# GpSimd's gathers held to three units ahead of VectorE, with five row buffers, in a two-layer graph kernel

**Trace summary.** One profiled execution on the slowest core, in us unless ns is written; L12 is line 12 of the kernel. 1 busy time (PEld: TensorE's weight loads), 2 busy tenths in 40 slices (PEclk: granted clock), 3 DMA queues, 4 the chain that ended last, 5 costly groups with the idle time before them and its releaser, 6 DMA issues. The chain is left out here.

```text
span 7975.1 us, 123543 instructions
## 1 busy us (share of the span) xinstructions
PE 6654.3 (83%) x30415; PEld 3497.9 (44%) x30415; DVE 5806.8 (73%) x14833; ACT 2766.9 (35%) x7059; POOL 5947.6 (75%) x6282
## 2 busy tenths in 40 slices
PE   7776667666776676767689999999999999999998
PEld 3333333333333333333345555555555555555555
DVE  5444444444444444444489999999999999999999
ACT  1111111111111111111155555555555555555554
POOL 6777777777777777777677777777777777777775
PEclk8878888888888888888799999999999999999998
DMA  2111111111111111111133333333333333333332
GB/s 33 16 16 16 16 16 16 16 16 16 16 16 16 16 16 16 16 16 16 38 76 67 64 64 69 64 66 67 64 69 64 64 68 64 64 68 64 64 68 53
DMA packets 640939, 333.85 MB, mean 42 GB/s; under 512 B 522497, under 2 KB 573244, under 8 KB 640622
## 3 DMA queue, kind: packets, MB, share of 16 engines
q0 software_dynamic: 200800, 205.61, 13.8%
q1 hardware_dynamic: 440120, 128.01, 9.5%
HBM read 326.70 MB, written 6.45 MB: 42 GB/s over the span
## 5 line engine op out<-in xcount | busy, mean ns | idle before, releaser
L592 PE MATMUL sums_all<-spread,hot 128*64 128x289 f32 x6250 | 2235.5, 520 | 1171.4 <-issue 626.0
L470 DVE TENSOR_TENSOR spread<-own_ps,rows 128x1440 f32<-128x1440 f32 x625 | 1036.1, 1658 | 1744.9 <-DMA rows<-in_x,idx_b 1004.1
L165 POOL DMA_INDIRECT rows<-table_dram,idx_a x1875 | 1783.4, 951 | 603.1 <-issue 585.9
L165 POOL DMA_INDIRECT rows<-in_x,idx_a x1890 | 1783.5, 944 | 602.2 <-issue 575.1
L592 PEld LDWEIGHTS sums_all<-spread,hot 128*64 128x64 f32 x6250 | 1013.4, 171 | 2086.2 <-issue 1735.3
L884 PE MATMUL sums_ps<-prods,hot 128*64 128x272 f32 x12500 | 1571.9, 397 | 54.8 <-DVE acc L1021 43.2
L165 POOL DMA_INDIRECT rows<-in_x,idx_b x1260 | 1189.2, 944 | 384.1 <-issue 383.4
L165 POOL DMA_INDIRECT rows<-table_dram,idx_b x1250 | 1190.7, 953 | 381.0 <-issue 373.0
L873 PE MATMUL radial_x<-w2p,hidden 128*128 128x384 f32 x3750 | 1378.6, 504 | 53.3 <-ACT hidden L849 53.3
L677 ACT ACTIVATE flat<-sums_all 64x289 f32<-64x289 f32 x625 | 253.9, 406 | 2851.3 <-PE sums_all L592 2851.3
L884 PEld LDWEIGHTS sums_ps<-prods,hot 128*64 128x64 f32 x12500 | 886.6, 137 | 807.8 <-DVE acc L1021 192.1
(11 more groups left out here) (149 smaller groups left out, 4669.6 us busy)
## 6 DMA issues: line engine op xcount, KB each, us to landing
dist_ab<-in_edge_weight SPq DMA_DIRECT2D x125, 480.0 KB
dist_ab<-in_edge_weight SPq DMA_DIRECT2D x125, 320.0 KB
rows<-in_x,idx_a POOLq DMA_INDIRECT x1890, 2.3
rows<-table_dram,idx_a POOLq DMA_INDIRECT x1875
rows<-in_x,idx_b POOLq DMA_INDIRECT x1260, 2.4
rows<-table_dram,idx_b POOLq DMA_INDIRECT x1250
vec_s<-in_edge_attr SPq DMA_DIRECT2D x126, 37.5 KB
idx_a<-in_src SPq DMA_DIRECT2D x251, 7.5 KB
```

The source lines that it names most:

```text
L165: pool.indirect_dma_start(out=rows[u][:, j, 0:width], out_offset=None, in_=table, in_offset=bass.IndirectOffsetOnAxis(ap=idx[u // 3][:, u ...
L470: dve.tensor_tensor(spread[s][:, :, 0:K].rearrange("e t (k c) -> e t k c", c=C), basis[s].unsqueeze(3).to_broadcast([P, G, 9, C]), rows[u] ...
L592: last = pe.matmul(sums_ps[s][0:WINDOW, 0:K + 1], hot[s][:, j, :], spread[s][:, j, :], start=(j == 0), stop=(j == G - 1))
```

**Starting point.**

| what | value |
|---|---|
| time of the profiled execution | 7976.97 us |
| its span | 7975.1 us |
| PE busy | 6654.3 us (83%) |
| DVE busy | 5806.8 us (73%) |
| POOL busy | 5947.6 us (75%), 6282 instructions |
| ACT busy | 2766.9 us (35%) |
| L165, first loop's gathers (`in_x`), both index tiles | 1783.5 + 1189.2 us busy |
| L165, second loop's gathers (`table_dram`), both index tiles | 1783.4 + 1190.7 us busy |

**Reference program.**

```python
def _L0_gnn_ref(x, pseudo, weight, root_w, root_b, edge_index):
    row, col = (edge_index[0], edge_index[1])
    basis = _basis(pseudo)                                   # 9 spline weights of an edge
    messages = jnp.einsum('ek,ei,kio->eo', basis, x[row], weight)
    out = jnp.zeros(...).at[col].add(messages)
    ...
def _L1_gnn_ref(features, abs_distances, rel_vec, edge_index, w1, b1, w2, b2):
    src, dst = (edge_index[0], edge_index[1])
    R = jax.nn.relu(abs_distances[:, None] @ w1 + b1) @ w2 + b2
    Y = spherical_harmonics(rel_vec)
    Fj = features[src]
    ...                                                      # products of R, Y and Fj, summed
    out = out.at[dst].add(msg)
    return out
x = _layernorm(x + _L0_gnn_ref(x, edge_attr_2, ..., edge_index), axis=-1)
x = _layernorm(x + _L1_gnn_ref(x, edge_weight, edge_attr_3, edge_index, ...), axis=-1)
```

**Change tried.** A constant `BEHIND = 2` is added to the counts that GpSimd waits for ahead of each unit's gathers. In both loops the gathers of a unit now wait for VectorE's use of the unit three before it, where they waited for the unit five before. The first loop's last batch is written out behind the loop, with the count held to what that loop's VectorE reaches. The buffers, the indices and the other engines' code stay as they are.

```diff
+BEHIND = 2
...
-                with pool.Fori(0, B) as i:
+
+                def body(i, last):
                     g = p * B + i
                     for u in range(U):
-                        pool.wait_ge(spread_ready, done(g, u))
+                        pool.wait_ge(spread_ready, done(g, min(u + BEHIND, U - 1) if last else u + BEHIND))
                         if u in (0, 3):
                             pool.wait_ge(idx_landed[u // 3], g * 16 + 32)
                         gather_unit(pool, x, idx, rows, C, u, gathers_begun, rows_landed)
+
+                with pool.Fori(0, B - 1) as i:
+                    body(i, False)
+                body(B - 1, True)
...
-                        pool.wait_ge(prods_ready[1], g * U + (u - U + 1 + CREDIT))
+                        pool.wait_ge(prods_ready[1], g * U + (u - U + 1 + CREDIT + BEHIND))
```

**Predicted.** The prediction took GpSimd to bound both loops. Two more units at 12.6 us, less 1 us hidden at the end, plus 1.5 us of stops, made about 13 us more: 7990 us, range 7983 to 8004 us.

**Outcome.** The edit hardly moved the run time (+0.14%).

The changed kernel takes 7991.45 us (median of 40 runs, 7985.6 to 7998.55) against 7980.86 us before (40 runs, 7974.64 to 7984.79): 10.6 us more. The ratio is 1.0014 with a 95% interval of 1.0009 to 1.0019, which is 7 to 15 us. The change is slower by little, but clear of noise. Its profiled execution took 7991.63 us with a span of 7989.8 us, and the granted clock is 0.904 in both profiles.

The account below looks back on a forecast made before the run.

Parts of the forecast that it names:

- GpSimd bounds both loops: Both loops: VectorE idles 1004.1 us for rows in the first; GpSimd gathers almost without a stop in the second.
- Nothing in the first loop: First loop: the spread three units back ends some 8 us before GpSimd asks for it, so no cost expected.
- Two more units at an unchanged pace, 12.6 us: Second loop, from 4024.25 us: GpSimd has 622 units left in place of 620, 2 x 6.28 = 12.6 us more.
- A few stops, 1 or 2 us: Second loop, steady state: the wait for three units back hardly binds; a few stops may add 1 or 2 us.
- VectorE trails by 1 us at the end, which hides that much: Second loop's end: VectorE trails the last landing by about 1 us, which hides that much of the cost.
- The strongest way to the other side: Second loop: VectorE's late units stop GpSimd 0.2 us once in each of 125 batches, 25 us more, about 8015 us.

**Why the prediction was nearly right, and which term was not.**

**The outcome and its main cause.** The change costs 10.6 us, in the second loop and by the medians nearly all of it early there. GpSimd, which bounds that loop, is held back sooner and has two units less in hand when VectorE begins. With the shorter lead in the second loop's first 40 batches alone the kernel lost 10.1 us (interval 2 to 17), with it in the other 85 alone 2.1 us (-7 to 7), and with the change in the first loop alone 0.6 us (-8 to 6). With the shorter lead in the first batch alone it lost 5.2 us (-2 to 12). So by the medians about half comes from the start and the other half from the wait that stays in force in the next 39 batches; the intervals are too wide to show this division.

**"GpSimd bounds both loops" held.** In the first loop VectorE idles as long for gathered rows as before (1002.5 us against 1004.1). In the second loop of the kernel before, from GpSimd's one long wait at 4024 us to its last gather, no gap between two gathers is over 0.31 us, so nothing holds GpSimd there. VectorE, busy for 3850 of 3907 us after the change against GpSimd's 2947, would seem to be the bound. The Trainium skill, on the page "Perfetto Trace Analysis", section "Identifying the Most-Contended Engine", takes the engine with the highest occupancy for the bottleneck, which is VectorE here. The trace disagrees: the 0.30 us between two gathers are not counted as busy, and GpSimd, 75% busy, made no stop before and 70 short stops, 12.3 us in all, after. Putting GpSimd back by four units once, with all later waits as before, cost 14.4 us (7 to 22) without a stop behind it.

**"Nothing in the first loop" held.** In the kernel after, VectorE's third `spread`, for which the loop's first gather now waits, ends 2.7 us before that gather starts at 59.03 us, no later than before (59.41 us). The change in the first loop alone cost 0.6 us.

**"Two more units at an unchanged pace, 12.6 us" was mis-sized.** The two units were there: the fourth unit's gather waited for VectorE's first products where the sixth's had. But with two units less in the first batch alone the kernel lost 5.2 us, and 12.6 us lie just above the interval. The pace was not unchanged. In units 25 to 99, while GpSimd still had its lead of five units, 27 to 34 gathers took over 1.005 us in three traces, against 0 to 13 in the four traces without that lead; the time over 0.944 us is 5.7 us against 1.4 us on average. So by this estimate 12.6 us of lead bought about 8 us, and the four units held back once, some 23 us by the same reckoning, about 19 us, which the interval of 7 to 22 us holds.

Where the long gathers fall is seen in the traces. All 679 of them, in seven traces from the release on, overlap one of three VectorE instructions of the second loop (those that make `turn_a`, `turn_b` and their difference), and of the gathers that overlap none of these, more than half of all, not one is long. While the lead shrank in the kernel before, a unit's first gather moved against the end of the products of the unit three before, from 11 us ahead of it (at the release) to 1 us ahead (unit 99), and so across VectorE's instructions; with the lead gone it starts about 1 us behind these products. That would explain why there are more long gathers during the lead. It is read from the traces; no run tested it.

**"A few stops, 1 or 2 us" was too low in the trace, and open in the time.** GpSimd made 70 short stops to wait for products, 12.3 us in all. The prediction held the gap between products and gather, 0.9 us, to be spare. It was not: where a gather did wait, it started 0.78 us or more behind the products, so only about 0.16 us of the 0.94 us was spare. The price of the stops is not settled. Those from the forty-first batch on, 6.2 us in the trace of the kernel that had only these, cost 2.1 us by the medians, with an interval up to 7 us. Those of the first 40 batches are 4.8 us in the trace of the kernel that kept the shorter lead there, which lost 4.9 us more than with the first batch alone, on another chip. Stops and overlong gathers together make 23.6 us after and 23.5 us before, as if one took the place of the other; but the same second loop gave 15.2 us in another trace, so this is not shown.

**"VectorE trails by 1 us at the end, which hides that much" failed.** VectorE takes up the last unit 3.31 us after its last gather starts, before and after, so nothing was hidden.

**The strongest way to the other side happened in part.** It was a stop of 0.2 us in each of the 125 batches, 25 us lost for good. There were 70 stops, most of about 0.17 us, but the 25 us did not follow.

By the medians the parts are 5.2 us with the first batch alone, 4.9 us more with the first 40 batches, and 2.1 us with the others: 12.2 us, against 13 us predicted and 10.6 us measured. The lead was priced too high and the stops, by these medians, too low; the two errors had opposite signs, so the near agreement is partly luck. So is that of the time itself: 7990 us was counted from a median of 7976.98 us in three runs, and 40 runs gave 7980.86 us. The profiles alone would have hidden the errors, since GpSimd's time from its long wait to its last gather differed by 12.3 us, almost exactly the 12.6 us forecast; it took the run with the first batch alone to see that this agreement was partly chance.

**What to carry to other kernels.**

Where an engine bounds a loop and starts it with a lead, holding it back costs at the start, by the work it can no longer do while the others get ready (here 14.4 us for four units, and 5.2 us by the medians for two). Price that first as units lost times the pace, and then ask whether the pace itself depends on how far ahead the engine is, by comparing windows with and without a lead. Compare traces of the same loop as well: two of them differed here by 8 us in overlong gathers alone. Before calling a gap between a producer and the wait that would bind spare, take off the time in which a wait that does bind is passed on: here that was 0.8 us of 0.9.

**What was not expected of the hardware.**

- From the end of VectorE's products to the start of a gather that waits for them took 0.78 us at the least, more than twice the 0.30 us that lies between two gathers which wait for nothing.
- A gather's issue on GpSimd is 0.94 us nearly always and up to 1.4 us now and then. In the second loop before, all 134 over 1.005 us overlap VectorE's `turn_a`, `turn_b` or their difference; in the first loop, which has none of these instructions, 2 of 3150 gathers are as long.
- In the first loop the rows land 2.3 us (median) after the gather starts. The Trainium skill, "Perfetto Trace Analysis", section "DMA Instruction — SWDGE (GPSIMD)", says that the profiled end is the end of writing descriptors and not of the transfer; the trace agrees, with 0.94 us of busy time and a landing 2.2 us or more after the start.
- The profile put most of the 70 stops down to "issue": a stop of 0.17 us on top of the usual 0.30 us shows only in the total and the longest of that row.
